# Where the weight splits of a four-layer graph network stand: at stage ends and amid the messages in place of stage starts

### What is the reference?

```python
for layer in (L0, L1, L2, L3):
    h = relu(layernorm(x)); x = x + layer(h)

# L0: agg = segment_sum(h[src], dst); u = (1 + eps) * h + agg
#     h + relu(batch_norm(relu(batch_norm(u @ W1 + b1)) @ W2 + b2))
# L1: two graph convolutions with self loops:
#     segment_sum((h @ W)[src] * dis[src] * dis[dst], dst) + b, relu between
# L2: 64 paths: edge_out[:, i3] += coeff * h[src][:, i1] * edge_attr[:, i2]
#     segment_sum(edge_out, dst)
# L3: h_out = segment_mean(h[src] - edge_attr, dst), h_in = segment_mean(h[dst] - edge_attr, src)
#     prelu(concat(h @ WS.T + .., h_out @ WO.T + h_in @ WI.T + ..) @ mlp_w.T + mlp_b)
```

### Which lines change?

1. `gin_up`, `gcn` and `last_layer` no longer split weights. The split parts live in tiles of the caller; for `gin_up` and `gcn` VectorE makes them at the end of the segment stage ahead of them.
2. In `sum_messages` ScalarE makes the high parts at the start, VectorE makes the low parts after GpSimd has issued the first four gathers and after the first group's coefficients. The last layer's weights are loaded after the third group of sides and split on VectorE in two steps, in groups 10 and 11 of 20.
3. The segment stages other than the first have four slots.
4. `path_products` issues the first attribute load on the first gathered group.
5. The rows of cut segments are kept in one shared tile, `t.cut_sum`, in place of a tile per stage.

```diff
-def split_weights(nc, v, raw, high, low, parts, halved, done):
+def split_weights(nc, v, raw, high, low, halved):
+    nc.vector.tensor_copy(high, raw).then_inc(halved, 1)
+    v.wait_ge(halved, 1)
+    nc.vector.tensor_tensor(low, raw, high.bitcast(F32), ALU.subtract)
 # sum_segments
-        x = sb("x", [P, SLOTS, GT, D])
+        slots = SLOTS if first else SLOTS + 1
+        x = sb("x", [P, slots, GT, D])
...
                     edge_groups(v, start, body)
                     if first:
                         index_nodes(nc, v, t, index, psum[7])
+                    v.wait_ge(w_loaded, 16)
+                    split_weights(nc, v, raw, high, low, w_halved)
+            else:
+                @block.vector
+                def _(v):
+                    v.wait_ge(w_loaded, 16)
+                    split_weights(nc, v, raw, high, low, w_halved)
 # gin_up (gcn and last_layer alike)
-                split_weights(nc, v, pool.w1_raw, wh[:], wl[:], 2, w_halved, w_split)
...
-                pe.wait_ge(w_split, 2)
 # path_products
-                sp.wait_ge(gathered[1], GT * 16)
+                sp.wait_ge(gathered[0], GT * 16)
                 load_attr(0)
 # sum_messages, GpSimd: behind each gather
+                    if g == 0 and k == GT - 1:
+                        pl.sem_inc(asked, 1)
 # sum_messages, VectorE: in body, behind the low parts of the group
+                    if g == EG:
+                        v.wait_ge(own_got, 16)
+                        nc.vector.tensor_copy(own_high, raw[0][:]).then_inc(own_halved, 1)
+                    if g == EG + 1:
+                        v.wait_ge(own_halved, 1)
+                        nc.vector.tensor_tensor(own_low, raw[0][:], own_high.bitcast(F32), ALU.subtract)
...
-                for n, (high, low) in enumerate(weights):
-                    nc.vector.tensor_copy(high[:], raw[n][:]).then_inc(weight_halved, 1)
+                def lower_weights(n):
+                    high, low = weights[n]
                     v.wait_ge(weight_halved, n + 1)
                     nc.vector.tensor_tensor(low[:], raw[n][:], high[:].bitcast(F32), ALU.subtract).then_inc(weight_split, 1)
-                side_groups(v, coefficients, body)
+                def start(g, par, i):
+                    v.wait_ge(asked, 1)
+                    lower_weights(0)
+                    coefficients(g, par, i)
+                    lower_weights(1)
+                side_groups(v, start, body)
 # sum_messages, ScalarE
                 def start(g, par, i):
+                    for n, (high, low) in enumerate(weights):
+                        nc.scalar.copy(high[:], raw[n][:]).then_inc(weight_halved, 1)
                     root(g, par, i)
 # sum_messages, TensorE: in body
+                    if g < 2:
+                        pe.wait_ge(weight_split, g + 1)
...
-                pe.wait_ge(weight_split, 2)
 # sum_messages, plain transfers
+                    if i == 2:
+                        sp.wait_ge(weight_split, 2)
+                        sp.dma_start(raw[0][:], own_folded).then_inc(own_got, 16)
                 load_kept_ends(sp, cut)
-                sp.wait_ge(weight_split, 2)
-                sp.dma_start(raw[0][:], own_folded).then_inc(own_got, 16)
-                sp.wait_ge(own_got, 16)
```

More of the change, by code:

```diff
@@ L801, in add_cut_rows, with make_cut_sum @@
                                  in_=t.cut_sum[:], in_offset=None, compute_op=ALU.add).then_inc(landed, 16)
-def make_cut_sum(nc, ctx, q, ends, name, psum):
+def make_cut_sum(nc, q, ends, rows, name, psum):
     c = Tables()
     c.q, c.dram, c.psum = q, ends, psum
-    c.ends = ctx.enter_context(nc.sbuf_tensor(f"{name}_ends", [ET, D], F32))
-    c.rows = c.ends
+    c.ends = c.rows = rows
     c.kept = [nc.alloc_semaphore(f"{name}_kept{par}") for par in range(2)]
@@ L839, in add_cut_sum, with sum_segments @@
     pl.wait_ge(c.landed, 16)
-def split_weights(nc, v, raw, high, low, parts, halved, done):
[L844 to L853, removed]
+def split_weights(nc, v, raw, high, low, halved):
+    nc.vector.tensor_copy(high, raw).then_inc(halved, 1)
+    v.wait_ge(halved, 1)
+    nc.vector.tensor_tensor(low, raw, high.bitcast(F32), ALU.subtract)
+def sum_segments(nc, t, rows, table, name, normed, weights, raw, high, low, times=None, first=False):
     q = 0
@@ L873, in sum_segments @@
         banks = 6 if first else 8
-        gathered, stored = [sem(f"gathered{s}") for s in range(SLOTS)], [sem(f"stored{p}") for p in range(2)]
-        kept, w_loaded, cut_added, cut_ready = [sem(f"kept{p}") for p in range(2)], sem("w_loaded"), sem("cut_added"), sem("cut_ready")
+        gathered, stored = [sem(f"gathered{s}") for s in range(slots)], [sem(f"stored{p}") for p in range(2)]
+        kept, w_loaded, w_halved, cut_added, cut_ready = [sem(f"kept{p}") for p in range(2)], sem("w_loaded"), sem("w_halved"), sem("cut_added"), sem("cut_ready")
         relued, widened, summed, copied = (sem(s) for s in ("relued", "widened", "summed", "copied"))
@@ L884, in _ @@
                 for g in range(EG):
-                    if g >= SLOTS:
-                        pl.wait_ge(used, tile_done(g - SLOTS, GT - 1))
+                    if g >= slots:
+                        pl.wait_ge(used, tile_done(g - slots, GT - 1))
                     for k in range(GT):
-                        nc.gpsimd.indirect_dma_start(out=x[:, g % SLOTS, k, :], out_offset=None, in_=rows,
-                                                     in_offset=bass.IndirectOffsetOnAxis(ap=t.other[q][:, g * GT + k:g * GT + k + 1], axis=0)).then_inc(gathered[g % SLOTS], 16)
+                        nc.gpsimd.indirect_dma_start(out=x[:, g % slots, k, :], out_offset=None, in_=rows,
+                                                     in_offset=bass.IndirectOffsetOnAxis(ap=t.other[q][:, g * GT + k:g * GT + k + 1], axis=0)).then_inc(gathered[g % slots], 16)
                 if first:
@@ L898, in coefficients @@
                     def coefficients(g, par, i):
-                        v.wait_ge(gathered[g % SLOTS], 64 * (g // SLOTS + 1))
-                        norm_statistics(nc, v, norm, x[:, g % SLOTS], g, par, GT)
+                        v.wait_ge(gathered[g % slots], 64 * (g // slots + 1))
+                        norm_statistics(nc, v, norm, x[:, g % slots], g, par, GT)
                         norm_coefficients(nc, v, norm, g, par, GT, times[:, DS(g * GT, GT)] if times is not None else None)
@@ L946, in bend @@
                         for k in range(GT):
-                            nc.scalar.activation(z[:, par, k, :], x[:, g % SLOTS, k, :], ACT.Relu, bias=norm.shift[:, par, k:k + 1],
+                            nc.scalar.activation(z[:, par, k, :], x[:, g % slots, k, :], ACT.Relu, bias=norm.shift[:, par, k:k + 1],
                                                  scale=norm.scale[:, par, k:k + 1]).then_inc(relued, 1)
@@ L983, in body @@
                     if not normed:
-                        pe.wait_ge(gathered[g % SLOTS], 64 * (g // SLOTS + 1))
+                        pe.wait_ge(gathered[g % slots], 64 * (g // slots + 1))
                     for k in range(GT):
@@ L988, in body @@
                         pe.wait_ge(copied, tile_done(g, k) - banks)
-                        nc.tensor.matmul(psum[(GT * g + k) % banks][:], same[:, par, k, :], z[:, par, k, :] if normed else x[:, g % SLOTS, k, :], start=True, stop=True).then_inc(summed, 1)
+                        nc.tensor.matmul(psum[(GT * g + k) % banks][:], same[:, par, k, :], z[:, par, k, :] if normed else x[:, g % slots, k, :], start=True, stop=True).then_inc(summed, 1)
                 edge_groups(pe, start, body)
@@ L1031, in make_pool, with gin_up @@
     return pool
-def gin_up(nc, t, x, eps, b1, stats, g1, be1, coef, w2, pool):
+def gin_up(nc, t, x, eps, wh, wl, b1, stats, g1, be1, coef, w2, pool):
     with ExitStack() as ctx:
@@ L1048, in gin_up @@
         bn = make_batch_norm(nc, ctx, "bn1", HC)
-        cut_landed, w_halved, w_split = sem("cut_landed"), sem("w_halved"), sem("w_split")
+        cut_landed = sem("cut_landed")
         next_loaded, next_halved, next_split, z_loaded = sem("next_loaded"), sem("next_halved"), sem("next_split"), sem("z_loaded")
@@ L1744, in row_broadcast, with gcn @@
     eng.dma_start(dst, vec.rearrange("(o d) -> o d", o=1).to_broadcast([P, vec.shape[0]])).then_inc(sem, 16)
-def gcn(nc, t, layer, rows, raw, b, out_rows, residual=None):
+def gcn(nc, t, layer, rows, wh, wl, b, out_rows, residual=None):
     normed = layer == 0
@@ L1937, in body @@
                             turn(*nxt)
-                pe.wait_ge(w_split, 1)
                 node_groups(pe, turn, body)
@@ L1967, in path_products @@
         norm = make_norm(nc, ctx, "pathn")
-        cut = make_cut_sum(nc, ctx, 0, t.ends[0], "path_cut", total[:, 0:D])
+        cut = make_cut_sum(nc, 0, t.ends[0], t.cut_sum, "path_cut", total[:, 0:D])
         attr_loaded = [sem(f"attr_loaded{p}") for p in range(2)]
@@ L2155, with sum_messages @@
 BEHIND = 4
```

(35 more changed lines are left out.)

11 lines of the change are left out of this document (1 added, 10 removed).

### What did one profiled run look like?

How to read it: one execution, slowest core, us unless ns; L and a number is a source line. 1 busy time by engine, 2 the same in 40 slices (tenths; PEclk the granted TensorE clock), 3 DMA queues, 4 the chain that set the end, 5 groups by cost and what they waited for, 6 DMA issues and landing times. The chain is left out here.

```text
span 2934.2 us, 38245 instructions
## 1 busy us (share of the span) xinstructions
PE 2505.1 (85%) x11495; PEld 1971.2 (67%) x11495; DVE 1883.1 (64%) x4253; ACT 1152.9 (39%) x1921; POOL 989.1 (34%) x964
## 2 busy tenths in 40 slices
PE   6759999998999997444999749996799499996998
PEld 3327888887888886421877517885567288885887
DVE  7566666665644555344888406775787366656887
ACT  2264444444433433346555421111222244433554
POOL 0242111104754002224322243232422467652444
PEclk8789999999999998567999879998899699997999
DMA  3287666665889766987776498996734568867774
GB/s 123 88 289 246 219 221 220 217 230 185 333 323 402 291 237 228 412 310 280 256 237 211 142 342 263 304 324 211 216 71 79 139 149 182 163 108 222 239 247 158
DMA packets 268918, 669.01 MB, mean 228 GB/s; under 512 B 29204, under 2 KB 32475, under 8 KB 255574
## 3 DMA queue, kind: packets, MB, share of 16 engines
q1 hardware_dynamic: 162186, 366.12, 35.2%
q0 software_dynamic: 65792, 178.28, 24.3%
q10 hardware_dynamic: 40800, 122.89, 10.9%
HBM read 382.56 MB, written 284.39 MB: 227 GB/s over the span
## 5 line engine op out<-in xcount | busy, mean ns | idle before, releaser
L154 PE MATMUL gcn_rps<-gcn_wh,gcn_al 128*128 128x512 f32 x632 | 251.6, 398 | 10.6 <-DVE gcn_al L1842 10.5
L154 PE MATMUL up_yps<-up_ah,up_wl 128*128 128x512 f32 (+1 forms) x640 | 248.5, 388 | 1.4 <-DVE up_al L1149 1.4
L154 PE MATMUL down_ps<-down_zh,pool_low 128*128 128x512 f32 (+1 forms) x640 | 246.8, 386 | 2.2 <-DVE down_zl L1595 2.2
L155 PE MATMUL gcn_rps<-gcn_wl,gcn_ah 128*128 128x512 f32 x632 | 247.2, 391 | 0.0
L156 PE MATMUL gcn_rps<-gcn_wh,gcn_ah 128*128 128x512 f32 x632 | 247.0, 391 | 0.0
L156 PE MATMUL up_yps<-up_ah,up_wh 128*128 128x512 f32 (+1 forms) x640 | 246.6, 385 | 0.0
L155 PE MATMUL up_yps<-up_al,up_wh 128*128 128x512 f32 (+1 forms) x640 | 246.6, 385 | 0.0
L155 PE MATMUL down_ps<-down_zl,pool_high 128*128 128x512 f32 (+1 forms) x640 | 246.5, 385 | 0.0
L156 PE MATMUL down_ps<-down_zh,pool_high 128*128 128x512 f32 (+1 forms) x640 | 246.5, 385 | 0.0
L1892 ACT CAST gcn_ah<-gcn_tps 128x512 fp32r<-128x512 f32 x158 | 84.5, 596 | 280.8 <-PE gcn_tps L1925 280.3
L1588 DVE CAST down_zh<-pool_z 128x512 fp32r<-128x512 f32 (+1 forms) x160 | 69.6, 438 | 187.1 <-PE down_ps L156 178.0
(11 more groups left out here) (412 smaller groups left out, 6346.8 us busy)
## 6 DMA issues: line engine op xcount, KB each, us to landing
y<-up_y ACTq DMA_DIRECT2D x38, 1024.0 KB, 4.1
pool_z<-y SPq DMA_DIRECT2D x19, 2048.0 KB, 11.7
sides<-down_const SPq DMA_DIRECT2D x20, 1024.0 KB, 12.9
seg_a<-gcnseg_out SPq DMA_DIRECT2D x20, 1024.0 KB, 6.8
up_x<-in_x SPq DMA_DIRECT2D x19, 1024.0 KB, 5.3
x<-up_x SPq DMA_DIRECT2D x19, 1024.0 KB
y<-down_y ACTq DMA_DIRECT2D x19, 1024.0 KB, 4.8
pool_z<-y SPq DMA_DIRECT2D x19, 1024.0 KB
```

What stands on the lines that cost most here:

```text
L154: nc.tensor.matmul(out, wl, ah, start=first, stop=False)
L155: nc.tensor.matmul(out, wh, al, start=False, stop=False)
```

### How fast was the old version?

| what | value |
|---|---|
| median of 3 runs | 2929.21 us |
| the profiled execution, its own time | 2936.11 us |
| its span in the trace | 2934.2 us |
| TensorE matmul busy | 2505.1 us (85%) |
| VectorE busy | 1883.1 us (64%) |
| ScalarE busy | 1152.9 us (39%) |
| GpSimd busy | 989.1 us (34%) |
| DMA | 669.01 MB, mean 228 GB/s |
| granted TensorE clock, mean | 0.92 |
| first convolution's segments, 1290 to 1378 us | TensorE busy 44.85 us, clock 0.80 |
| second convolution's segments, 1667 to 1738 us | TensorE busy 43.58 us, clock 0.81 |
| path products, 2035 to 2303 us | TensorE busy 213.85 us, VectorE 185.65 us |
| messages, 2303 to 2646 us | TensorE busy 313.26 us, VectorE 210.51 us |

### Did it help?

The edit hardly moved the run time (-0.21%).

The kernel after takes 2925.22 us (median of 20 runs, 2918.34 to 2928.31), the kernel before, timed beside it, 2931.51 us (2923.17 to 2937.94). The ratio is 0.9979 with a 95% interval of 0.9972 to 0.9987: about 6.3 us less, 3.8 to 8.2 us by the interval.

A forecast was written before the change was run, and what follows sets the result against it. The prediction took the latency of each stage's first transfers, not TensorE, as the bound where the change acts. Its terms, 4.2 + 4 + 4 + 4 - 1, sum to about 15 us gained: 2914 us, range 2904 to 2927.

The forecast's parts named there:

- the shorter scatters at the stage starts: Two convolutions, up stage, last layer: about 1 us of each first scatter's issue is due to the neighbouring splits; 4 us gained.
- the fourth slot: Segment stages: GpSimd waits up to 3.67 us per group for a slot; 3 us gained in the first convolution's, 1 us second.
- the own-weight split: Last layer's weights split amid the messages: costs TensorE perhaps 1 us.
- the earlier attribute load in the path products: Path start: load released one gather group, about 4.9 us, sooner but competing with the second group's gathers; 4 us gained.
- the less disturbed gathers of the messages: Messages' start: first four gathers at 0.95 us each without splits beside them, first rows and first product 4.2 us sooner.
- The competition that the forecast named: Path start: the earlier attribute load competes with the second group's gathers, so 4 us expected of about 4.9 us.
- Nothing was charged at the segment ends: Ends of segment stages: splits are done about when the last stores land, so no cost charged.
- The rival of the forecast: Earlier loads and fourth slot crowd awaited transfers, and segment-end splits outlast the stores: about 2940 us; slower given 0.05.

### Why the gain was less than half of the forecast

The forecast was 2914 us, a gain of about 15 us made of four gains of about 4 us and a loss of 1 us. It got the direction right, and its range of 2904 to 2927 us holds the 2925.22 us near its upper end, but the gain is 6.3 us (3.8 to 8.2 us). The main cause is that two of the four gains, 8 us of the 15, did not come: the shorter scatters at the stage starts and the fourth slot. With these two kept (the splits at the segment stages' ends, four slots) and the path's load and the messages' splits put back, the kernel took 2943.39 us against 2939.39 us (ratio 1.0009, 0.9997 to 1.0021): at most 0.9 us of gain, where the forecast gave these parts, with the own-weight split, 7 us. The other two came at about their size: the earlier attribute load in the path products and the less disturbed gathers of the messages. With these and the last layer's change alone, three slots and the splits of the up stage and the convolutions at their starts again, the kernel took 2935.24 us against 2939.39 us (ratio 0.9984, 0.9971 to 0.9998).

- **Scatters at four stage starts, forecast 4 us, measured nothing clear of the spread.** The step that failed read a shorter issue as a sooner landing. The issue did shrink, from 2.22 to 2.50 us down to 1.48 to 1.50 us on the scatters of the up stage and the convolutions, and from 2.51 to 1.55 us on the last layer's first. In the traces before and after, the up stage gained 0.75 us and the second convolution 0.93 us, the first convolution lost 0.26 us and the last layer 0.16 us, about 1.25 us in all. The traces of variants of the two kernels show that most of this is spread: from the scatter to the first transposing matmul the second convolution takes 19.07 to 20.56 us in five kernels with the short issue and the loads in front, 19.99 and 19.48 us in two with the long one; the up stage, from its first load to its first matmul, 15.46 to 16.13 us in six against 16.59 and 16.00 us in two. In the convolutions the scatter is issued 0.8 us behind a plain load of 1 MB (in the second, two such loads) and its landing waits for the loads around it. In the first convolution the gather that waits for it came 6.12 us after a scatter of 2.39 us and 6.21 us after one of 1.48 us; with the plain loads held back until the scatter had landed it came after 3.73 us, in the second convolution after 4.07 us instead of 7.69 us. The Trainium skill, "DMA: Bandwidth & Descriptors", section "Issuing engines are not separate DMA queues", states that transfers started by the scalar, sync or gpsimd engine end up on the same 16 DMA engines and interleave there. These runs agree: 6.21 us beside the loads, 3.73 us without them.
- **The fourth slot, forecast 3 + 1 us, measured none.** With three slots and the rest of the change the kernel took 2925.28 us against 2930.93 us, ratio 0.9981 (0.9971 to 0.9991), where the whole change has 0.9979; 4 us would be a ratio 0.0014 higher. The wait of up to 3.67 us for a slot was real and off the path: the first convolution's last gather is issued 6 us sooner with four slots, 52.1 us and not 58.2 us after the first, but the last activation comes 73.8 us after it with four and 73.1 us with three. ScalarE is busy 55.38 of 64.90 us there, which is the likely reason. The forecast saw that ScalarE was nearly full and still booked 3 us. In the second convolution's segments ScalarE waits 21.8 us for stores; a third output buffer cut that to 2.5 us, but its waits for TensorE grew from 17.0 to 32.8 us, and the scatter of the cut rows came 1.8 us sooner. That the transfers' bandwidth paces the rest is argued, not shown.
- **The messages' gathers, forecast 4.2 us, measured 3.35 us to the first matmul.** The mechanism held: beside VectorE's splits three of the first four gathers took 1.90 to 2.72 us, and after the change only the third took 2.07 us. In six kernels with the change the first matmul comes 17.05 to 18.90 us after the first gather, in two without it 21.33 and 21.81 us, so the gain is between 2.4 and 4.8 us and the forecast lies within. The term took all four gathers at 0.95 us. The third still took 2.07 us, because the first subtraction began at 2295.26 us, ahead of the third and fourth gathers (2296.31 and 2298.68 us): the signal that should come behind the fourth gather came ahead of it. With both subtractions behind the first coefficients the third and fourth took 0.94 and 0.95 us and the first rows came 0.9 us sooner; that this reached the first matmul is not shown. The Trainium skill, "SBUF — State Buffer", section "Who interferes with whom", states that a VectorE instruction with two SBUF inputs contends with a GpSimd instruction that reads SBUF, and that their shared port pair is an exclusive lock. The trace agrees for the third gather: it starts inside the subtraction, takes 2.07 us and ends 0.83 us after it. It shows no such wait for the second, already under way when the subtraction began: the two overlap by 0.74 us, and the gather takes 0.98 us and the subtraction its usual 2.29 us.
- **The path's attribute load, forecast 4 us, measured 2.9 us.** In six kernels with the early load the first term comes 24.20 to 25.34 us after the first gather, in two without it 27.59 and 29.36 us, so the gain is between 2.3 and 5.2 us and the forecast lies within. The competition that the forecast named is there: the second group's rows now land beside the attributes, and its activations start 8.88 us after the first group's (2038.59 and 2047.47 us), 4.92 us before the change. The first term then waits 3.97 us for these activations, so the gain ends there and not at the load.
- **What it charged, and what it did not.** The own-weight split amid the messages was put at 1 us. From the messages' first matmul to the last layer's first load it is 320.96 us before, and 320.93 to 322.10 us (mean 321.5 us) in the seven kernels that split there: about 0.5 us, with a spread twice as large. Nothing was charged at the segment ends, on the ground that the splits are done when the last stores land. In the second convolution's segments that was wrong: VectorE is idle there and splits amid the gathers, two of which take 1.62 and 2.72 us. From the first gather to the scatter of the cut rows this stage takes 71.60 to 72.11 us in five kernels with the split there and 71.22 and 71.23 us in two without it, about 0.6 us more; that the two gathers are the cause is argued, not shown. The first convolution's segments take 81.30 to 84.58 us with the split and 80.47 and 84.02 us without it, too wide a spread to tell.

By the two traces the path and the messages less the own-weight split make 2.9 + 3.35 - 0.5 = 5.75 us, inside the interval of the measured gain; what the starts and the segment ends add and take is about as large as the scatter of the traces.

The rival of the forecast, 2940 us because the earlier transfers crowd those that stages wait for, did not come about as a total. Its mechanism did, in the path: with the early load the second group's activations come 8.2 to 9.4 us after the first group's, without it 4.9 us. What of the path's gain that cost is not shown.

### What carries over to other kernels?

A shorter issue of a small transfer is worth something only if the issue, and not the transfers queued around it, sets the landing; look at what was issued just ahead of it and try it in the other order. A wait for a free slot on an engine that runs ahead is no gain to book until the engine that paces the stage has been found, and that engine's last instruction, not the last gather, tells. When a transfer is moved forward, take as its gain only the distance to the next releaser, and price what it does to the transfers it now meets. Before a gain of one microsecond is read from one pair of traces, look at the same stretch in every other trace whose program is the same there.

### What did the runs show of the hardware that was not expected?

- A small scatter behind a plain load of 1 MB issued 0.8 us ahead: the gather that waits for it starts 6.2 us after it, and 3.7 us after it with the plain loads held back; with two plain loads of 1 MB ahead 7.7 us against 4.1 us.
- Gathers beside VectorE's splitting of tiles in SBUF took 1.62 to 2.72 us to issue, 0.94 us without it, and several end 0.81 to 0.83 us after a subtraction (2308.87 + 2.72 = 2311.59 us against 2308.48 + 2.29 = 2310.77 us before the change). Gathers beside ScalarE's rounding copies of the same size took 0.98 and 1.02 us.
- GpSimd's semaphore increment, placed behind four gathers in its program, ran at 2294.9 us, ahead of the second of them (2295.03 us), and released VectorE before the third had started (2295.26 us against 2296.31 us).
- The granted clock differs between traces, and not by kernel. In the first 12 us of the up stage's products its mean was 0.62 to 0.67 in four traces and 0.84 to 0.88 in four others, a mix of the two levels of 1.2 and 2.4 GHz; the kernel before is in the first four, the kernel after in the second, and there are variants of the changed kernel in both. All the stage's products took 472.3 to 472.9 us in the first four and 470.8 to 470.9 us in the others. In the path products, from the first term to the messages' first gather, five traces took 242.3 to 243.3 us at a mean clock of 0.90 to 0.91, and three took 245.1 to 245.2 us at 0.89. Such differences are as large as the gains that were sought.
